# Expert tiles of a mixture-of-experts layer taken in pairs, with one more wait ahead of the stores

## Chip, cores and metric

The kernel runs on one core of one Trainium2 chip. The metric is device time in microseconds (us), the median of three runs. A core has the engines TensorE (PE), VectorE (DVE), ScalarE (ACT), GpSimd (POOL) and SyncE (SP), each with its own queue of instructions, which wait for each other through semaphores. SP, ACT and POOL issue DMA transfers.

## The reference

One decoder block in float32 over 16 sequences of 128 tokens, width 256: a gated mix of linear and windowed attention, a cross-attention, and a feed-forward layer with 32 routed experts (hidden width 128, four per token) and a shared one. Each of the three is followed by a residual sum and a layer norm. What the change touches is the routed part:

```python
x = _layernorm(x + _L0_attn_ref(x, ...), axis=-1)
x = _layernorm(x + _L0_xattn_ref(x, ctx_1024, ctx_1024, ...), axis=-1)
x = _layernorm(x + _L0_ffn_ref(x, ...), axis=-1)

# in _L0_ffn_ref, tokens: 2048 x 256
topk_idx, topk_w = _route(tokens, router_weight, router_bias)   # 4 of 32 experts, weights sum to 2.5
gate_vals = jax.nn.silu(jnp.einsum('th,eih->tei', tokens, gate_w))
up_vals = jnp.einsum('th,eih->tei', tokens, up_w)
expert_out = jnp.einsum('tei,ehi->teh', gate_vals * up_vals, down_w)
sel = jnp.take_along_axis(expert_out, topk_idx[:, :, None], axis=1)
mixed = (sel * topk_w[:, :, None]).sum(1)
return mixed + shared
```

## The kernel before

Float32 matmuls are made of three float16 ones (high x high, high x low, low x high). The routing stage writes every token's row four times to a table in DRAM, `x_rows`, sorted by expert: GpSimd issues 64 indirect scatters (L1390). A row carries the token's 256 values as high and low halves, the row of `y_rows` where its result belongs, and its weight. `expert_layer` then works through tiles of 128 rows of that table. The first NE = 32 tiles are the first tile of each expert ("by expert"); the others, up to NT = 95, hold what an expert has beyond its first 128 rows and are taken from a table that VectorE works out on the chip ("by table").

Each engine runs one loop over steps i, and in step i does the parts of several tiles, each part with a lag:

- SP gathers tile n from `x_rows` into one of G = 15 buffers `xg` (L2077). It waits until the tile 15 before has been used.
- PE, in this order in each step: the gate and up products of tile i-3 (L2251 by expert, 12 matmuls of 128 columns; L2282 by table, 6 of 256), for table tiles the transpose of the hidden block of tile i-5 (L2292), the four transposes of tile i (L2300), and the down product of tile i-7 or i-8 (L2311, three matmuls of 256 columns).
- ACT: copies the transposed tile to `gT` (L2118), rounds the hidden block to `eh_hi` (L2123, L2127), takes the silu (L2132).
- DVE: result to one of YO = 8 buffers `yo` (L2191 by expert, times the weight; L2193 by table), the index column to `ix` (L2197), `eh_lo` (L2201), and the hidden block `eh` (L2210, L2213).
- POOL: stores the result's 128 rows to `y_rows` with an indirect DMA (L2093). It waits for the result (`yo_r`) and the index (`ix_r`).

A product's bank in PSUM is one of three for gate and up (banks 0 to 2), one of two for down (3, 4), one of three for the transposes (5 to 7), where the transposed hidden block shares the bank. Order of work is written out by hand, with lags `L_...`. Behind the last tile SP waits until all stores have landed, reads `y_rows` back, and POOL, DVE, PE and ACT sum the four results of each token, add the residual and norm (L2084 to L2142, L2317 on).

The shared expert's products (L1919, L1766) and sums run just ahead of this on PE, ACT and DVE, while the last scatters are issued.

Of the kernel before, what the change touches and what calls it, by code (L numbers as in the profile page):

```python
# [35 lines left out]
LATE_PADS = {8: (16, 24), 15: (24, 32)}  # L36
PAD_PARTS = 16
ROUTE_SCALE = 2.5
NT = NE + NB * TOPK - 1
# [1922 lines left out]
def expert_layer(nc, c, st, consts, out):  # L1962
# [34 lines left out]
    with ExitStack() as before_tail:  # L1997
        def s3t(name, shape, dt=F32):
            return before_tail.enter_context(nc.sbuf_tensor(name, shape, dt))

        ix = s3t("ix", [P, IX, 1], U32)
        yo = c.front[:, 8 * D:8 * D + 2 * YO * D].bitcast(F32).rearrange("p (q d) -> p q d", q=YO)
        gT = s3t("gT", [P, U, 2, KT, P], F16)
        eg = c.front[:, 8 * D + 2 * YO * D:8 * D + 2 * YO * D + 2 * U * EI].bitcast(F32).rearrange("p (u w) -> p u w", u=U)
        eh = s3t("eh", [P, U, EI])
        eh_hi = s3t("eh_hi", [P, U, EI], F16)
        eh_lo = s3t("eh_lo", [P, U, EI], F16)

    words = c.xT[:].rearrange("p n s k t -> p (n s k t)").bitcast(U32)
    xg = words[:, 0:G * RW].rearrange("p (g w) -> p g w", g=G)  # L2010
# [14 lines left out]
    dn_ps, yo_r = sem("dn_ps"), sem("yo_r")  # L2025
    stored = [sem(f"stored{k}") for k in range(YO)]
# [12 lines left out]
    def xg_word(dt, q, w):  # L2039
        return xg[:, q, D + w:D + w + 1].bitcast(dt)  # L2040
# [4 lines left out]
    def by_expert(n):  # L2045
        return live(n, NE)

    def by_table(n):
        return NE <= n < NT

# [3 lines left out]
    def on_sync(sp, read_up_to, pad_rows):  # L2054
# [4 lines left out]
        for n in range(NT):  # L2059
# [10 lines left out]
            if n < G:  # L2070
# [6 lines left out]
            sp.dma_start(xg[:, n % G], c.x_rows[bass.ds(rows[n % REGS] if n >= NE else rows[n], P), :]).then_inc(gathered[n % G], 16)  # L2077

        for q in range(YO):
            sp.wait_ge(stored[q], 16 * len(range(q, NT, YO)))  # L2080
# [29 lines left out]
    def on_scalar(act):  # L2110
        def tile(i, s, h):
            n = i - L_GT
            if live(n, NT):
                act.wait_ge(gt_ps, n + 1)
                wait(act, gu_ps, n - U + 1)
                if by_table(n - L_TR):
                    act.wait_ge(ehlo_r, n - L_TR + 1)
                act.activation(gT[:, n % U], GT_BANK[n % len(GT_BANK)], ACT.Copy).then_inc(gt_r, 1)  # L2118
            for n in due(i, L_HI):
                wait(act, dn_ps, n - U + 1)  # L2120
                if by_expert(n):
                    act.wait_ge(eh_r, n + 1)
                    act.activation(eh_hi[:, n % U], eh[:, n % U], ACT.Copy).then_inc(ehhi_r, 1)  # L2123
                else:
                    act.wait_ge(tr_ps, n - NE + 1)
                    act.wait_ge(gt_ps, min(n + L_TR + 1, NT))
                    act.activation(eh_hi[:, n % U], TR_BANK[(n + L_TR) % len(TR_BANK)], ACT.Copy).then_inc(ehhi_r, 1)  # L2127
            n = i - L_SILU
            if live(n, NT):
                act.wait_ge(gu_ps, n + 1)  # L2130
                wait(act, eh_r, n - U + 1)
                act.activation(eg[:, n % U], GU_BANK[n % len(GU_BANK)][:, 0:EI], ACT.Silu).then_inc(eg_r, 1)  # L2132

        unrolled(LAG3, tile, NT)
# [46 lines left out]
    def on_vector(dve):  # L2181
        def tile(i, s, h):
# [4 lines left out]
            for n in due(i, L_YO):  # L2187
                dve.wait_ge(dn_ps, n + 1)
                wait(dve, stored[n % YO], 16 * (n // YO))
# [5 lines left out]
            if live(n, NT):  # L2195
                dve.wait_ge(gathered[n % G], 16 * (n // G + 1))
                dve.tensor_copy(ix[:, n % IX], xg_word(U32, n % G, 0)).then_inc(ix_r, 1)  # L2197
            for n in due(i, L_HI):
                dve.wait_ge(ehhi_r, n + 1)
                wait(dve, dn_ps, n - U + 1)  # L2200
                dve.tensor_tensor(eh_lo[:, n % U], eh[:, n % U] if by_expert(n) else TR_BANK[(n + L_TR) % len(TR_BANK)], eh_hi[:, n % U], ALU.subtract).then_inc(ehlo_r, 1)  # L2201
            n = i - L_SILU
            if live(n, NT):
                dve.wait_ge(eg_r, n + 1)
                if by_expert(n - U):
                    dve.wait_ge(ehlo_r, n - U + 1)
                elif by_table(n - U):
                    dve.wait_ge(tr_ps, n - U - NE + 1)
# [169 lines left out]
```

## Time and profile before

| | |
|---|---|
| time, median of 3 runs | 769.81 us (769.65 to 773.45) |
| span of the profiled execution | 771.7 us; no other time of that execution is given, it lies 1.9 us over the median and inside the runs |
| busy: PE, PE weight loads | 602.3 us (78%), 489.9 us |
| busy: DVE, ACT, POOL | 517.8 (67%), 484.5 (63%), 474.2 us (61%) |
| routed experts, first transposes to last store | 549.0 to 728.4 us |
| mean granted TensorE clock | 0.93 of full speed |

All times in the rows are microseconds from the start of the span of one profiled execution, unless marked ns. A line L2093 is a line of the kernel. In a timeline, [2.30 <-PE bank L2311] means that the engine sat idle for 2.30 us before this instruction and what released it; `issue` and `remote` stand for nothing that the profile shows. The start of a matmul is recorded, its end is modelled, and neither says when its semaphore was seen. The page cuts the span into 40 slices of 19.3 us.

### The profile page before, as it was taken

How to read it: one execution, taken by the hardware profiler on the slowest of the kernel's cores; microseconds unless marked ns; L12 is line 12 of the kernel's file. 1: busy time of each engine (PE TensorE's matmuls, PEld its weight loads, DVE VectorE, ACT ScalarE, POOL GpSimd, SP SyncE). 2: the span in 40 equal slices, each digit the busy share in tenths (PEclk: the TensorE clock that was granted, in tenths of full speed). 3: DMA queues.
4: the chain of work that ended last, by engine and by line, in shares of the span. 5: the costliest groups of instructions: out<-in, count | busy, mean ns of one | idle time of the engine just before them, and what ended most of it. 6: DMA issues, size and time to landing. Idle time of an engine off the chain costs nothing.

```text
span 771.7 us, 24579 instructions
## 1 busy us (share of the span) xinstructions
PE 602.3 (78%) x8258; PEld 489.9 (63%) x8258; DVE 517.8 (67%) x2067; ACT 484.5 (63%) x1325; POOL 474.2 (61%) x622
## 2 busy tenths in 40 slices
PE   2899999999997568888778877563787777777383
PEld 1678989888886546566556655452776666566262
DVE  3988999988885236999999765452554545454374
ACT  3889999998997337777777654511455555454122
POOL 4758999999898713448667534542055555455583
PEclk9999999999998769999999868767999999999788
DMA  9310000001000022345554522347443454442193
GB/s 294 107 27 3 3 2 3 3 15 50 2 3 2 1 70 71 104 151 159 176 166 145 180 89 70 103 147 217 134 122 110 110 157 140 131 135 77 51 360 145
DMA packets 53641, 77.81 MB, mean 101 GB/s; under 512 B 8456, under 2 KB 42512, under 8 KB 52880
## 3 DMA queue, kind: packets, MB, share of 16 engines
q1 hardware_dynamic: 42768, 56.50, 25.1%
q0 software_dynamic: 7632, 16.87, 6.1%
q10 hardware_dynamic: 3120, 2.88, 1.1%
q8 instruction: 69, 1.13, 0.6%
q14 instruction: 52, 0.43, 0.2%
HBM read 48.62 MB, written 27.49 MB: 99 GB/s over the span
## 4 chain that ended last, share of the span: by engine, by line
PE 25%; DVE 15%; issue 11%; another core or an unknown queue 4%; ACT 4%; POOL 3%; DMA 1%; DVEq 0%; ACTq 0%; POOLq 0%; SPq 0%
PE bank L2311 6%; PE bank L2282 4%; DVE mnx L1541 3%; PE bank L2300 2%; PE bank L1766 2%; PE bank L1838 2%; PE bank L2251 2%; PE bank L2292 1%; PE bank L1919 1%; PE bank L1841 1%; DVE eh L2213 1%; PE bank L1815 1%; POOL ya L2101 1%; DVE we_lo L1581 1%
## 5 line engine op out<-in xcount | busy, mean ns | idle before, releaser
L2093 POOL DMA_INDIRECT y_rows<-front,ix x95 | 93.5, 984 | 106.8 <-DVE ix L2197 82.6
L566 ACT ACTIVATE sc<-sc,mn 128x128 f32<-128x128 f32 x256 | 82.5, 416 | 2.2 <-DVE mn L785 2.2
L1390 POOL DMA_INDIRECT x_rows<-rows,slot_ix x64 | 64.8, 1012 | 21.3 <-issue 13.2
L2118 ACT ACTIVATE gT<-bank 128x512 f16<-128x512 f16 x95 | 56.4, 595 | 29.5 <-DVE eh_lo L2201 12.6
L785 DVE CUSTOM_DVE_ANT_0 sc<-bank,rel 128x128 f32<-128x128 f32 x256 | 57.6, 285 | 0.8 <-issue 0.5
L2193 DVE COPY front<-bank 128x256 f32<-128x256 f32 x63 | 26.4, 419 | 43.5 <-PE bank L2311 43.2
L794 DVE TENSOR_TENSOR pT_lo<-bank,pT_hi 128x512 f16<-128x512 f32 x64 | 43.1, 675 | 5.1 <-ACT pT_hi L573 5.0
L1455 ACT ACTIVATE pT<-bank 128x512 f32<-128x512 f32 x64 | 33.9, 597 | 15.3 <-PE bank L1841 13.0
L969 PE MATMUL bank<-hT,w_hi 128*128 128x128 f16 x384 | 42.4, 224 | 1.2 <-POOL hT L376 0.9
L1541 DVE TENSOR_REDUCE mnx<-bank 128x4 f32<-128x512 f32 x64 | 39.7, 682 | 5.3 <-PE bank L1815 5.2
L1766 PE MATMUL bank<-w_hi,front 128*128 128x256 f16 x120 | 26.4, 322 | 19.3 <-DVE front L1707 19.3
L573 ACT ACTIVATE pT_hi<-bank 128x512 f16<-128x512 f32 x64 | 38.5, 603 | 4.5 <-PE bank L928 4.2
L2127 ACT ACTIVATE eh_hi<-bank 128x128 f16<-128x128 f32 x63 | 17.3, 274 | 37.5 <-PE bank L2311 36.8
L2282 PE MATMUL bank<-we_hi,gT 128*128 x252 | 37.9, 273 | 3.1 <-issue 2.2
L928 PE MATMUL bank<-ident,sc 128*128 128x128 f32 x256 | 39.4, 276 | 1.1 <-DVE k_lo L775 1.1
L2292 PE MATMUL bank<-ident,eh 128*128 128x128 f32 x63 | 17.8, 283 | 26.6 <-DVE eh L2213 25.8
L2300 PE MATMUL bank<-ident,hT 128*128 128x128 f16 x380 | 37.1, 219 | 1.6 <-DVE front L2191 0.7
L1497 ACT ACTIVATE front<-bank 128x256 f32<-128x256 f32 x16 | 6.0, 383 | 50.5 <-PE bank L1919 26.2
L1364 POOL TENSOR_TENSOR we_lo<-east,we_hi 128x256 f16<-128x256 f32 x48 | 31.2, 681 | 7.7 <-ACT we_hi L1423 7.4
L1372 POOL TENSOR_SCALAR xvar<-xmv 128x1 f32<-128x1 f32 x16 | 3.6, 226 | 52.4 <-DVE xmv L1605 52.4
L1838 PE MATMUL bank<-front 32*128 32x128 f16 x768 | 32.1, 228 | 2.7 <-issue 2.4
L2191 DVE TENSOR_SCALAR front<-bank,hT 128x256 f32<-128x256 f32 x32 | 15.3, 480 | 27.0 <-remote 17.0
(318 smaller groups left out, 2403.4 us busy)
## 6 DMA issues: line engine op xcount, KB each, us to landing
east<-in_experts SPq DMA_DIRECT2D x32, 384.0 KB
hT<-x_rows SPq DMA_DIRECT2D x95, 129.0 KB
rows<-xhl SPq DMA_DIRECT2D x16, 512.0 KB, 3.8
hT<-y_rows SPq DMA_DIRECT2D x16, 512.0 KB, 5.3
x_rows<-pad_block SPq DMA_DIRECT2D x32, 129.0 KB, 2.9
wst<-in_wcat SPq DMA_DIRECT2D x8, 256.0 KB, 6.8
front<-in_ctx_t SPq DMA_DIRECT2D x16, 128.0 KB, 2.9
out<-fin ACTq DMA_DIRECT2D x16, 128.0 KB, 5.0
```

Source lines behind the costliest of these rows:

```text
L566: done = act.activation(sc[:, g, j], sc[:, g, j], ACT.Exp, bias=mn[:, n % 2, g, j:j + 1], scale=-1.0)
L785: dve.tensor_tensor_reduce(out=sc[:, g, j], in0=sc_bank[g][:, j * P:(j + 1) * P], in1=rel[:, g, j], scale=-1.0, scalar=-NEG, op0=ALU.add, ...
L794: dve.tensor_tensor(pT_lo[:, g % 2], pT_bank[g][:].rearrange("p (h k) -> p h k", h=GH), pT_hi[:, g % 2], ALU.subtract).then_inc(pT_rd[g], 1)
L969: last = pe.matmul(room[u][:, m * P:(m + 1) * P], w[:, k, col + m * P:col + (m + 1) * P], hT[:, n, hp, k], start=t == 0 and not bias, stop ...
L1390: pool.indirect_dma_start(shared.x_rows, bass.IndirectOffsetOnAxis(ap=slot_ix[:, n, k:k + 1], axis=0), rows4[:, q, k], None).then_inc(shar ...
L1541: dve.tensor_reduce(mnx[:, n % 2, g], sc_bank[g][:].rearrange("p (h k) -> p h k", h=GH), AX_X, ALU.min).then_inc(xmn_r[g], 1)
L1838: pe.matmul(scT_bank[j][:, at], kk[r, s, m, b], qq[r, s, m], start=t == 0, stop=False)
L2093: pool.indirect_dma_start(c.y_rows, bass.IndirectOffsetOnAxis(ap=ix[:, n % IX], axis=0), yo[:, n % YO], None, bounds_check=NDEST - 1, oob_ ...
L2118: act.activation(gT[:, n % U], GT_BANK[n % len(GT_BANK)], ACT.Copy).then_inc(gt_r, 1)
L2282: done = pe.matmul(GU_BANK[n % len(GU_BANK)][:, 0:2 * EI].rearrange("p (m w) -> p m w", m=2), gT[:, n % U, x_, k], E[y_][k][:, :, bass.ds( ...
L2300: done = pe.transpose(GT_BANK[n % len(GT_BANK)][:, part, k], xg.bitcast(F16)[:, n % G, (part * KT + k) * P:(part * KT + k + 1) * P], c.ide ...
L2311: done = pe.matmul(DN_BANK[n % 2][:, 0:D].rearrange("p (h w) -> p h w", h=2), H[x_][:, n % U], E[y_][KT][:, :, bass.ds(e, EI)], start=t == ...
```

## The change

All engines work on pairs of tiles: a step is one pair, NPAIR = 48, so NT rises from 95 to 96. Each instruction of ACT and DVE and each semaphore covers a pair where it can; matmuls and stores stay one per tile. Two banks of PSUM serve each kind: gate and up 0 and 1, down 3 and 4, transposes 5 and 6, transposed hidden blocks 2 and 7 (bank 2 also the table's). Buffers are counted in pairs: U 6 to 3, G 15 to 7, IX 20 to 12, YO 8 to 4. The index and the weight are copied together to `ix`, which moves into `front`. SP waits for `gt_ps` and `ix_r` of seven pairs before instead of for results. POOL no longer waits for `ix_r`; for every second pair (n even) it waits for `gt_ps`, the transposes of a pair that is six (by expert) or seven (by table) steps newer. One transfer of padding rows is issued one tile sooner.

```diff
-LATE_PADS = {8: (16, 24), 15: (24, 32)}
+LATE_PADS = {8: (16, 24), 14: (24, 32)}
-NT = NE + NB * TOPK - 1
+NT = NE + NB * TOPK
...
-    U = 6
-    G = 15
-    IX = 20
-    YO = 8
+    NPAIR, NEPAIR = NT // 2, NE // 2
+    U = 3
+    G = 7
+    IX = 12
+    YO = 4
-    L_IX = 2
-    L_GT, L_GU, L_SILU, L_TR = 2, 3, 4, 5
-    L_HI, L_DN, L_YO = (5, 6), (7, 8), (8, 9)
+    L_GT, L_GU, L_SILU, L_TR = 1, 2, 3, 4
+    L_HI, L_DN, L_YO = (4, 5), (5, 6), (6, 7)
...
-    TAB_BANK = banks[4]
-    GT_BANK = [b[:].bitcast(F16)[:, 0:2 * D].rearrange("p (s k t) -> p s k t", s=2, k=KT) for b in banks[5:8]]
-    TR_BANK = [b[:, D:D + P] for b in banks[5:8]]
-    GU_BANK, DN_BANK = banks[0:3], banks[3:5]
+    TAB_BANK = banks[2]
+    GT_BANK = [b[:].bitcast(F16).rearrange("p (h s k t) -> p h s k t", h=2, s=2, k=KT) for b in banks[5:7]]
+    GU_BANK = [b[:].rearrange("p (h m w) -> p h m w", h=2, m=2) for b in banks[0:2]]
+    TR_BANK = [b[:, 0:2 * P].rearrange("p (h t) -> p h t", h=2) for b in (banks[2], banks[7])]
+    DN_BANK = [b[:].rearrange("p (h d) -> p h d", h=2) for b in banks[3:5]]
...
-            if by_expert(n - G):
-                sp.wait_ge(yo_r, n - G + 1)
-            elif by_table(n - G):
-                sp.wait_ge(eh_r, n - G + 1)
-                sp.wait_ge(ix_r, n - G + 1)
+            wait(sp, gt_ps, p - G + 1)
+            wait(sp, ix_r, p - G + 1)
...
-        for n in range(NT):
+        for n in range(NPAIR):
             pool.wait_ge(yo_r, n + 1)
-            pool.wait_ge(ix_r, n + 1)
-            pool.indirect_dma_start(c.y_rows, bass.IndirectOffsetOnAxis(ap=ix[:, n % IX], axis=0),
-                                    yo[:, n % YO], None, bounds_check=NDEST - 1, oob_is_err=False).then_inc(stored[n % YO], 16)
+            if n % 2 == 0:
+                pool.wait_ge(gt_ps, min(n + L_DN[by_table(n)] + 2, NPAIR))
+            for h in range(2):
+                pool.indirect_dma_start(c.y_rows, bass.IndirectOffsetOnAxis(ap=ix[:, n % IX, h, 0:1], axis=0),
+                                        yo[:, n % YO, h], None, bounds_check=NDEST - 1, oob_is_err=False).then_inc(stored[n % YO], 16)
...
-                act.activation(gT[:, n % U], GT_BANK[n % len(GT_BANK)], ACT.Copy).then_inc(gt_r, 1)
+                act.activation(gT[:, n % U], GT_BANK[n % 2], ACT.Copy).then_inc(gt_r, 1)
...
-                    dve.tensor_scalar(yo[:, n % YO], DN_BANK[n % 2][:, 0:D], xg_word(F32, n % G, 1), None, ALU.mult).then_inc(yo_r, 1)
+                    dve.tensor_scalar(yo[:, n % YO, 0], DN_BANK[n % 2][:, 0], row_weight(n, 0), None, ALU.mult).then_inc(yo_half, 1)
+                    dve.tensor_scalar(yo[:, n % YO, 1], DN_BANK[n % 2][:, 1], row_weight(n, 1), None, ALU.mult).then_inc(yo_r, 1)
                 else:
-                    dve.tensor_copy(yo[:, n % YO], DN_BANK[n % 2][:, 0:D]).then_inc(yo_r, 1)
-            n = i - L_IX
+                    dve.tensor_copy(yo[:, n % YO], DN_BANK[n % 2]).then_inc(yo_r, 1)
+            n = i - L_GT
...
-                dve.tensor_copy(ix[:, n % IX], xg_word(U32, n % G, 0)).then_inc(ix_r, 1)
+                wait(dve, stored[n % YO], 32 * ((n - IX) // YO + 1))
+                dve.tensor_copy(ix[:, n % IX], xg[:, n % G, :, D:D + 2]).then_inc(ix_r, 1)
...
-                wait(pe, eh_r, n - len(GU_BANK) + 1)
+                wait(pe, eh_r, n - 1)
+                for q in range(2):
+                    e, o, x = owners[2 * n + q], GU_BANK[n % 2][:, q], gT[:, n % U, q]
...
             n = i - L_TR
             if by_table(n):
+                if n == NEPAIR:
+                    shared_done(banks[7])
+                    pe.wait_ge(tab_ready, 2)
+                if by_table(n - 2):
+                    pe.wait_ge(ehlo_r, n - 1)
                 pe.wait_ge(eh_r, n + 1)
-                pe.transpose(TR_BANK[i % len(TR_BANK)], eh[:, n % U], ident[:]).then_inc(tr_ps, 1)
+                for q in range(2):
+                    done = pe.transpose(TR_BANK[n % 2][:, q], eh[:, n % U, q], ident[:])
+                done.then_inc(tr_ps, 1)
```

## Rows read from the trace of the kernel before

**Rows 1.** The page: span, and granted clock in 40 slices.

```profile
span 771.7 us, 24579 instructions
...
PEclk9999999999998769999999868767999999999788
```

**Rows 2.** The chain of waits in order of time: start, length, what.

```profile
717.49 1.84 PE bank L2311 x3
...
724.79 2.08 DMA y_rows<-front,ix
```

**Rows 3.** Timeline at the end of the experts: start, length, engine, instruction.

```profile
711.93 0.39 PE L2300 MATMUL bank<-ident,hT 128*128 128x128 f16 x4
...
727.37 0.98 POOL L2093 DMA_INDIRECT y_rows<-front,ix  x1 [0.30 <-issue]
```

**Rows 4.** Waits, 557.9 to 719: total, times, longest, in us.

```profile
POOL y_rows L2093 <- DVE ix L2197: 82.6, 28, 29.9
DVE front L2193 <- PE bank L2311: 41.7, 20, 2.4
```

**Rows 5.** Timeline, one period with table tiles.

```profile
638.94 0.98 POOL L2093 DMA_INDIRECT y_rows<-front,ix  x1 [2.10 <-DVE ix L2197]
...
639.41 0.27 PE L2311 MATMUL bank<-we_lo,eh_hi 128*128 x1
...
639.81 0.41 DVE L2193 COPY front<-bank 128x256 f32<-128x256 f32 x1
...
640.73 0.27 PE L2311 MATMUL bank<-we_lo,eh_hi 128*128 x1
...
641.52 0.98 POOL L2093 DMA_INDIRECT y_rows<-front,ix  x1 [0.30 <-issue]
...
642.59 0.38 PE L2282 MATMUL bank<-we_lo,gT 128*128 x2
643.39 0.42 DVE L2193 COPY front<-bank 128x256 f32<-128x256 f32 x1 [2.30 <-PE bank L2311]
...
644.59 0.98 POOL L2093 DMA_INDIRECT y_rows<-front,ix  x1 [2.08 <-DVE ix L2197]
```

**Rows 6.** Timeline in the routing stage, eight scatters in a row.

```profile
521.42 0.28 PE L1919 MATMUL bank<-hT,w_hi 128*128 128x128 f16 x2
...
527.05 0.96 POOL L1390 DMA_INDIRECT x_rows<-rows,slot_ix  x1 [0.30 <-issue]
530.15 0.38 ACT L1497 ACTIVATE front<-bank 128x256 f32<-128x256 f32 x1 [7.25 <-remote]
```

**Rows 7.** Timeline, a hold with expert-major tiles.

```profile
584.98 0.98 POOL L2093 DMA_INDIRECT y_rows<-front,ix  x1 [0.30 <-issue]
...
586.01 0.23 PE L2251 MATMUL bank<-gT,we_lo 128*128 128x128 f16 x1 [0.50 <-issue]
...
586.83 0.48 DVE L2191 TENSOR_SCALAR front<-bank,hT 128x256 f32<-128x256 f32 x1 [2.87 <-remote]
```

**Rows 8.** Timeline, the one burst of four stores.

```profile
604.90 0.98 POOL L2093 DMA_INDIRECT y_rows<-front,ix  x1 [2.04 <-DVE ix L2197]
...
609.02 0.98 POOL L2093 DMA_INDIRECT y_rows<-front,ix  x1 [0.56 <-issue]
...
610.86 0.48 DVE L2191 TENSOR_SCALAR front<-bank,hT 128x256 f32<-128x256 f32 x1 [2.29 <-PE bank L2311]
...
612.13 0.98 POOL L2093 DMA_INDIRECT y_rows<-front,ix  x1 [2.12 <-DVE ix L2197]
```

**Rows 9.** Busy time by engine, clock, DMA in one window.

```profile
604.00:719.00 115.00, 86.05 (x855) 72.55 (x855) 59.41 (x253) 59.80 (x187) 61.03 (x62) 1.00 0.42 124
```

**Rows 10.** Groups of instructions by line and form: busy, mean ns, idle before.

```profile
L1712 DVE TENSOR_TENSOR xs<-bank,xs 128x512 f32<-128x512 f32 x1 | 0.7, 691 | 1.7 <-PE bank L1766 1.7
```

**Rows 11.** Timeline, the first transposes and the first store.

```profile
549.04 0.61 PE L2300 MATMUL bank<-ident,hT 128*128 128x128 f16 x8
...
557.92 1.00 POOL L2093 DMA_INDIRECT y_rows<-front,ix  x1 [29.91 <-DVE ix L2197]
```

More of the change, by code:

```diff
@@ L2244, in on_tensor, with pair_step @@
     def on_tensor(pe, shared_done):
-        def products(o, lhs, rhs, tiles, width):
-            for m in range(tiles):
-                t = 0
-                for x_, y_ in ((0, 0), (0, 1), (1, 0)):
-                    for k in range(KT):
-                        done = pe.matmul(o[:, m * width:(m + 1) * width], lhs(x_, k, m), rhs(y_, k, m),
-                                         start=t == 0, stop=t == 5)
-                        t += 1
-            return done
         owners = [e * EI for e in range(NE)]
-        def tile(i, s, h):
+        def pair_step(i, s, h):
             if i == L_GU + 1:
@@ L2269, in tile @@
                         skip_runtime_bounds_check_because="the table's values are at most (NE - 1) * EI")
                     owners.extend(values)
-                e = owners[n]
                 pe.wait_ge(gt_r, n + 1)
-                wait(pe, eh_r, n - len(GU_BANK) + 1)
-                if by_expert(n):
-                    products(GU_BANK[n % len(GU_BANK)], lambda s_, k, m: E[s_][k][:, m, bass.ds(e, EI)], lambda s_, k, m: gT[:, n % U, s_, k], 2, P
-                             ).then_inc(gu_ps, 1)
-                else:
-                    t = 0
-                    for x_, y_ in ((0, 0), (1, 0), (0, 1)):
-                        for k in range(KT):
-                            done = pe.matmul(GU_BANK[n % len(GU_BANK)][:, 0:2 * EI].rearrange("p (m w) -> p m w", m=2), gT[:, n % U, x_, k],
-                                             E[y_][k][:, :, bass.ds(e, EI)], start=t == 0, stop=t == 5)
-                            t += 1
-                    done.then_inc(gu_ps, 1)
@@ L2286, in tile @@
-            wait(pe, gt_r, min(i - len(GT_BANK) + 1, NT))
-            if by_table(i - len(TR_BANK) - L_TR):
-                pe.wait_ge(ehlo_r, i - len(TR_BANK) - L_TR + 1)
+                wait(pe, eh_r, n - 1)
+                for q in range(2):
+                    e, o, x = owners[2 * n + q], GU_BANK[n % 2][:, q], gT[:, n % U, q]
+                    if by_expert(n):
+                        for m in range(2):
+                            t = 0
+                            for x_, y_ in ((0, 0), (0, 1), (1, 0)):
+                                for k in range(KT):
+                                    done = pe.matmul(o[:, m], E[x_][k][:, m, bass.ds(e, EI)], x[:, y_, k], start=t == 0, stop=t == 5)
+                                    t += 1
+                    else:
+                        t = 0
+                        for x_, y_ in ((0, 0), (1, 0), (0, 1)):
+                            for k in range(KT):
+                                done = pe.matmul(o, x[:, x_, k], E[y_][k][:, :, bass.ds(e, EI)], start=t == 0, stop=t == 5)
+                                t += 1
@@ L2293, in tile @@
+                done.then_inc(tr_ps, 1)
             n = i
-            if live(n, NT):
-                pe.wait_ge(gathered[n % G], 16 * (n // G + 1))
-                if n < len(GT_BANK):
-                    shared_done(banks[5 + n])
-                for part in range(2):
-                    for k in range(KT):
-                        done = pe.transpose(GT_BANK[n % len(GT_BANK)][:, part, k], xg.bitcast(F16)[:, n % G, (part * KT + k) * P:(part * KT + k + 1) * P],
-                                            c.ident16[:])
+            if live(n, NPAIR):
+                pe.wait_ge(gathered[n % G], 32 * (n // G + 1))
+                wait(pe, gt_r, n - 1)
+                for q in range(2):
+                    for part in range(2):
+                        for k in range(KT):
+                            done = pe.transpose(GT_BANK[n % 2][:, q, part, k],
+                                                xg.bitcast(F16)[:, n % G, q, (part * KT + k) * P:(part * KT + k + 1) * P], c.ident16[:])
@@ L2307, in tile @@
                 wait(pe, yo_r, n - 1)
-                if n == 1:
-                    pe.wait_ge(tab_ready, 2)
-                for t, (x_, y_) in enumerate(((0, 0), (1, 0), (0, 1))):
-                    done = pe.matmul(DN_BANK[n % 2][:, 0:D].rearrange("p (h w) -> p h w", h=2), H[x_][:, n % U], E[y_][KT][:, :, bass.ds(e, EI)],
-                                     start=t == 0, stop=t == 2)
+                for q in range(2):
+                    e = owners[2 * n + q]
+                    for t, (x_, y_) in enumerate(((0, 0), (1, 0), (0, 1))):
+                        done = pe.matmul(DN_BANK[n % 2][:, q].rearrange("p (h w) -> p h w", h=2), H[x_][:, n % U, q], E[y_][KT][:, :, bass.ds(e, EI)],
+                                         start=t == 0, stop=t == 2)
                 done.then_inc(dn_ps, 1)
-        unrolled(LAG3, tile, NT)
+        unrolled(LAG3, pair_step, NPAIR)
         for n in range(NB):
```

85 lines of the change are left out of this document (42 added, 43 removed).

## The prediction

> **What bounds the kernel now.** I read the page first, its busy times (PE 78% of the span, the others less) and its slices [rows 1]: the span is 771.7 us and no engine is at its limit. The chain of waits in order of time [rows 2] says where the end is made: the expert layer's products up to about 718, the last stores to y_rows and their landing, the closing sums. All that the change touches lies between 549 and the last store, which starts at 727.37 [rows 3]; 771.7 - 727.4 = 44.3 us follow that it leaves alone. So I forecast the start of the last store.
>
> The waits inside that stretch [rows 4] show three engines waiting for each other: GpSimd 82.6 us for a new result (29.9 of it before the first store), VectorE 41.7 us for the down product (L2311), and TensorE in turn for their results. A ring of waits names no cause, so I read one period in order of time [rows 5]. Undisturbed, TensorE ends a tile's down product at 639.41 and the next at 640.73: 1.31 us per tile, the sum of its own matmuls (ten 0.11 apart, four transposes half of that). GpSimd starts three stores from 638.94 to 641.52: 1.29 us each, back to back. Then all stop. The down product recorded at 640.73 reaches VectorE at 643.39, 2.66 us later, where the one before it (639.41 to 639.81) took 0.40. TensorE's records run on to 642.97, so it issued work whose completion nobody saw. From the release to the next store, at 644.59, it is another 1.20 us (the copy's 0.42, then GpSimd's waits). The period is 644.59 - 638.94 = 5.65 us for three stores, 1.88 per tile instead of 1.31.
>
> Two other places tie this to back-to-back indirect transfers, not to the experts' ring. In the routing stage the last of eight scatters in a row, 1.27 us apart, starts at 527.05; ScalarE gets a product of TensorE, whose last record is at 521.42, only at 530.15, 3.1 us after the last scatter started [rows 6]. And with expert-major tiles TensorE itself crawls during a third store: two matmuls in a row, one of them at 586.01, stand 0.5 us after the end of the last, with nothing that the profile shows in their way [rows 7]. I call this the **hold**: completions of TensorE come late from about the second store of a burst on, and are out some 1.85 us after its last store has started (643.39 - 641.52 = 1.87 in rows 5, 586.83 - 584.98 = 1.85 in rows 7). A burst of k stores then has a period of 1.29 (k-1) + 1.85 + 1.2: 5.63 for three, as seen. A burst of four stands in the trace too [rows 8]: 604.90 to 612.13, 7.23 us, released 1.84 after the fourth; 6.97 if its one gap of 0.56 were 0.30.
>
> **The change part by part.**
>
> *Pairs.* The same matmuls and stores, one tile more (96 for 95). ScalarE and VectorE get fewer, wider instructions. Both are busy only half of the stretch (TensorE three quarters, with its clock granted in full) [rows 9], so what they save is worth nothing by itself. But the copy of a result stands between the release and the next burst: by the 128x512 row it takes 0.69 where 0.42 stood, 0.27 later; for an expert pair two scalings of 0.48 [rows 7] stand there, 0.5 later [rows 10]. The merged index copy and the earlier gathers (SP now waits for transposes of seven pairs before, not for a result) lie under gathers that no engine waits for in rows 4: nothing. The cover is 14 tiles deep, over 20 us at 1.81; only a gather slower than that would show.
>
> *Depth.* Lags are about the same in steps, but a step is now two tiles, so the pipeline is twice as deep in time, and VectorE's and ScalarE's results for the next steps exist before a hold begins. TensorE needs 2 x 2.62 = 5.24 us of issue per burst of four (table tiles). It can issue through most of the hold, as it did up to 642.97 in rows 5, so the stores stay the bound.
>
> *The extra wait.* Behind it in GpSimd's queue stand all later stores, and behind those VectorE (a ring of four pairs of results), the last landing and the closing sums. It lets the stores of an even pair n go only after the transposes of the pair six (experts) or seven steps on. The down product of pair n+1 follows those by six matmuls, 0.66 us, and is recorded just when the burst's first store starts. In rows 5 the product recorded 0.47 after the first store came through, the one 1.79 after it was held. So both pairs are ready and bursts are four stores long. The wait itself ends early enough to add nothing in table pairs, since both completions are released together.
>
> *Period of four.* 3 x 1.29 + 1.85 + 1.2 = 6.92; with the wider copy 7.2 (table), 7.4 (experts). Rows 8 give 6.97 + 0.27 = 7.24, and I take 7.24 and 7.5. Bounds: below, a release 0.3 earlier (6.9 and 7.1); above, the release comes later as the burst grows, as the 3.1 for eight in rows 6 allows, by 0.5 (7.7 and 8.0). I stay near rows 8, the nearest case.
>
> *Start.* Work of TensorE from its first transposes at 549.04 [rows 11] to those of pair 6: seven pairs of transposes at 0.44 are 3.1, five pairs of products at 1.34 are 6.7, a down product 0.7, the table's matmul 0.5, about 1.0 for the first gT, 0.7 to GpSimd. First burst at 561.7, against 557.92 now. The fill runs without holds meanwhile.
>
> *Sum.* From pair 11 on the products beside the bursts are of table tiles: 5.5 bursts x 7.5 = 41.3, to 603.0. 14.5 x 7.24 = 105.0 bring pair 40 to 708.0, one more pair 42 to 715.2. From there no transposes are waited for, and twelve stores remain: 11 x 1.29 = 14.2, with one gap of 1.0 as a guess from the ends of holds. Last store at 730.4, now 727.37: the span grows by 3.0 us. The shorter time per tile in the middle (1.81 for 1.88 over some 60 tiles, 4 us) is paid back by a first store 3.8 us later and by 16 instead of 10 stores left when the last transpose is done, at 711.93 now [rows 3]. The profiled span is 1.9 us over the runs' median of 769.81, so the sum is 769.8 + 3.0 = 772.8. With the low periods the last store starts at 722 (time 764), with the high ones at 740 (783).
>
> A page bears on TensorE's part. The Trainium skill, "TensorE: Matmul & The Clock Gate", Architectural detail, gives its queue 64 instructions. Rows 5 agree: some 30 matmuls, each with a weight load, are recorded from the first held completion to 642.97. As an estimate from that page, expert matmuls at 0.064 us would run on for 32 x 0.064 = 2.0 us of a hold of 4.7, and TensorE would need 4.9 + 2.7 = 7.6 per burst, so 7.6 for 7.5 in 5.5 bursts: half a microsecond more in the sum.
>
> **The rivals.**
>
> 1. *Longer bursts are cheaper than I count* (chance 0.20): the next pair is ready sooner after the release, or bursts run on into it. For it: rows 8, where the release didn't grow from three to four. Against: the 1.20 us after the release in rows 5. Periods 6.7 and 6.9, last store near 720: time 762.
>
> 2. *There is no hold; the pause is the ring of waits* (0.08): the deeper pipeline removes it and TensorE sets 1.31 per tile. 60 tiles save up to 0.5 each: time 742. For it: rows 4. Against: rows 6, where no such ring exists. The Trainium skill, "SBUF — State Buffer", SBUF: two separate sides, says that TensorE waits for nobody there, which speaks for this rival; rows 6 and 7 show TensorE late while transfers are issued, so the trace doesn't bear it out.
>
> 3. *Slower: the second pair is caught by the hold* (0.12). If the product of pair n+1 completes later than between the 0.47 and 1.79 of rows 5, bursts stay at two stores. Two bursts of two are 2 x (1.29 + 1.85 + 1.2) = 8.7 in place of 7.3: 20 x 1.4 = 28 us more, time 801. That the wait is never last would have the same price.
>
> 4. *Slower: the hold grows with the burst* (0.18): 7.7 and 8.0, time 783.
>
> 5. *Slower: the clock falls* (0.07). In rows 1 it falls in slices 27 and 28, where rows 6 lie, not after a burst of four. If it fell to the lower level in half of the bursts, the 5.24 us of issue would be near 8.5 there: some 30 us, time 800.
>
> **How the numbers follow.** My sum has 0.35. Within 0.5% (3.9 us, about what a measurement of this kernel can tell from no change) lie most of it and a little of rivals 1 and 4: 0.35. Faster: rivals 1 and 2 and an edge of the sum, 0.30. Slower: rivals 3 to 5 less that share, 0.35. I predict **772.3**, the sum less half a microsecond, because the restart in rows 8 had two waits on GpSimd for each store, of which pairs keep one. The range is 760 to 788, from rival 1 to a little beyond rival 4; rival 2 and most of 3 and 5 lie outside, some 0.2.
>
> **What would show it.** Right: stores in groups of four, 1.29 apart, a group every 7.0 to 7.5 us; first store near 562, last near 730; over 3 us from a down product's record to its copy once in each group. Wrong: groups of two (rival 3); longer groups or periods under 6.9 (rival 1); 0.4 from product to copy throughout (rival 2); release over 2.2 us after the fourth store (rival 4); a clock below full between 560 and 720 (rival 5).

## The result, and the profile after

The kernel after takes 780.94 us in the median of four runs (778.98 to 783.48), beside 769.73 for the kernel before on the same chip: a ratio of 1.0125, 95% interval 1.009 to 1.016. It is slower by about 9.6 us by the ratio and by 11.2 by the medians; the prediction had 772.3, with a range of 760 to 788. The profiled execution took 778.98 us, the fastest of the four; a run takes some 1.8 us more than its span, so the profiled execution of before (span 771.7) must be its slowest run, 773.45, some 3.7 us over the median. The two profiles therefore show less of the difference than the medians do. Its page, span and granted clock in 40 slices (before: [rows 1]):

```profile
span 777.2 us, 23954 instructions
PEclk9999999999998759999999986876999999999787
```

The span grew by 5.5 us only, from 771.7. That is not the whole of it: the first transposes stand at 546.79 here and at 549.04 in [rows 11], though nothing ahead of them was changed. In kernels of this study whose code is the same up to there they stand anywhere from 546.3 to 552.4. So I measure the routed experts from their own first transposes to the start of the last store: 549.04 to 727.37 before, 178.3 us; 546.79 to 734.32 after, 187.5 us. The span's 5.5 us are these 9.2, less 2.25 for the earlier start and less 1.4 behind the last store.

The waits of after from 557.9 to 719, largest first (engine and line that waited, who released it, total us, times, longest; before: [rows 4]):

```profile
ACT gT L2117 <- remote: 54.6, 13, 5.4
POOL y_rows L2094 <- PE bank L2297: 49.7, 4, 36.5
DVE front L2191 <- remote: 42.5, 11, 4.3
ACT gT L2117 <- PE bank L2297: 36.9, 13, 5.4
```

The second row is the added wait, seen: L2297 are the transposes. It ends last four times only, 36.5 us at the start and 13.2 in three places later. One undisturbed period of table pairs in the timeline (start, duration, engine, line, operation, idle time before and its releaser; before: [rows 5]):

```profile
684.18 0.98 POOL L2094 DMA_INDIRECT y_rows<-front  x1 [2.38 <-DVE front L2191]
...
685.47 0.98 POOL L2094 DMA_INDIRECT y_rows<-front  x1 [0.30 <-issue]
...
686.76 0.98 POOL L2094 DMA_INDIRECT y_rows<-front  x1 [0.30 <-issue]
...
687.68 0.27 PE L2307 MATMUL bank<-we_lo,eh_hi 128*128 x1
...
688.05 0.98 POOL L2094 DMA_INDIRECT y_rows<-front  x1 [0.30 <-issue]
...
690.00 0.69 DVE L2191 COPY front<-bank 128x512 f32<-128x512 f32 x1 [3.57 <-remote]
...
691.46 0.98 POOL L2094 DMA_INDIRECT y_rows<-front  x1 [2.43 <-DVE front L2191]
```

Four stores 1.29 apart, the release 1.95 after the fourth started, the next burst 1.46 after the copy began: 7.28 us. The down product recorded at 687.68 is copied at 690.00, 2.32 later and not over 3 as the prediction said. Every burst of after is of this kind, 7.38 to 7.51 apart for experts and 7.07 to 7.33 for table pairs, apart from four: 11.30 at 612.47, 8.23 at 638.20, 7.68 at 653.68 and 8.26 at 668.69. (In the burst at 653.68 the second store starts 1.94 after the first; the others are 1.29 apart throughout.) The last twelve stores start at 720.14 without a gap.

The long cycle, GpSimd first, then ScalarE, then TensorE:

```profile
616.34 0.98 POOL L2094 DMA_INDIRECT y_rows<-front  x1 [0.30 <-issue]
623.77 0.98 POOL L2094 DMA_INDIRECT y_rows<-front  x1 [6.45 <-PE bank L2297]
```
```profile
618.23 1.02 ACT L2117 ACTIVATE gT<-bank 128x1024 f16<-128x1024 f16 x1 [5.40 <-remote]
619.15 0.38 ACT L2124 ACTIVATE eh_hi<-bank 128x256 f16<-128x256 f32 x1
619.42 0.39 ACT L2129 ACTIVATE front<-bank 128x256 f32<-128x256 f32 x1
619.68 1.04 ACT L2117 ACTIVATE gT<-bank 128x1024 f16<-128x1024 f16 x1
```
```profile
614.06 0.61 PE L2297 MATMUL bank<-ident,hT 128*128 128x128 f16 x8
614.51 0.60 PE L2276 MATMUL bank<-we_hi,gT 128*128 x4
...
616.03 0.61 PE L2297 MATMUL bank<-ident,hT 128*128 128x128 f16 x8
...
617.03 0.27 PE L2307 MATMUL bank<-we_lo,eh_hi 128*128 x1
620.79 0.61 PE L2276 MATMUL bank<-we_hi,gT 128*128 x4 [3.49 <-ACT gT L2117]
...
622.32 0.61 PE L2297 MATMUL bank<-ident,hT 128*128 128x128 f16 x8
```

Behind the transposes of 614.06 comes no down product: expert pair 15 was due a step earlier, table pair 16 is due a step later, because the lags L_DN are (5, 6). In each hold of a table burst TensorE can issue two steps and no third, since the third needs a gT made from transposes whose completion is held. Here three steps are needed before pairs 16 and 17 may be stored, so one of them, 620.79 to 622.9, runs after the release at 618.23.

The two cycles of 8.2 us are the clock. Busy time of each engine in three stretches of the first of them (length, PE, PEld, DVE, ACT, POOL, then the granted clock, DMA share, GB/s):

```profile
638.20:639.10 0.90, 0.00 (x0) 0.00 (x0) 0.90 (x4) 0.90 (x3) 0.90 (x1) 1.00 0.37 84
639.10:641.20 2.10, 2.04 (x11) 1.54 (x12) 1.34 (x5) 0.60 (x3) 1.49 (x3) 0.58 0.62 190
641.20:643.00 1.80, 1.80 (x15) 1.67 (x13) 0.00 (x0) 0.00 (x0) 1.50 (x2) 0.54 0.70 249
643.00:646.00 3.00, 3.00 (x34) 2.73 (x32) 1.48 (x5) 1.94 (x4) 0.06 (x1) 1.00 0.13 44
```

For some 3.4 us the clock stands at its lower level, 1.2 of 2.4 GHz. TensorE then doesn't get its two steps into the hold, and again the wait for the transposes is last. The page's slices of 19 us hide this. A third spell of 3.4 us, from 567.8, stands in an expert burst with a period of 7.43 and costs nothing.

As far as these profiles show, a spell costs time in a table burst only together with the extra wait. In the kernel without that wait (among the experiments below), the burst from 659.07 to 666.40, 7.33 us, is as long as its neighbours although the clock is at its lower level through the hold:

```profile
659.07 0.98 POOL L2092 DMA_INDIRECT y_rows<-front  x1 [2.36 <-DVE front L2189]
...
660.60:663.90 3.30, 3.30 (x22) 2.65 (x20) 0.70 (x3) 0.00 (x0) 2.69 (x3) 0.50 0.78 226
...
666.40 0.98 POOL L2092 DMA_INDIRECT y_rows<-front  x1 [2.48 <-DVE front L2189]
```

The same holds there for a spell at 704.9 (period 7.30), with the wait one step older for one at 652.2 (7.35), and with halves and equal lags without the wait for one at 668.4 (7.11).

### The profile page after: what moved, and what is told of

It reads as the page before. It is cut to its first block, busy times and chain, and to the rows that moved or that the text cites. A ratio compares the mean times of both kernels' runs of the same rounds, so it can differ in the third digit from the quotient of the medians.

```text
span 777.2 us, 23954 instructions
## 1 busy us (share of the span) xinstructions
PE 604.6 (78%) x8272; PEld 494.0 (64%) x8272; DVE 504.1 (65%) x1927; ACT 466.3 (60%) x1184; POOL 476.5 (61%) x623
## 4 chain that ended last, share of the span: by engine, by line
PE 19%; DVE 14%; issue 11%; ACT 7%; another core or an unknown queue 7%; POOL 5%; DMA 1%; ACTq 0%; DVEq 0%; POOLq 0%; SPq 0%
PE bank L2276 5%; PE bank L1766 2%; DVE mnx L1541 2%; PE bank L2307 2%; PE bank L1919 2%; PE bank L2297 1%; ACT gT L2117 1%; POOL y_rows L2094 1%; PE bank L1838 1%; DVE we_lo L1581 1%; ACT eh_hi L2124 1%; PE bank L2270 1%; DMA y_rows<-front 1%; POOL ya L2102 1%
## 5 line engine op out<-in xcount | busy, mean ns | idle before, releaser
L2094 POOL DMA_INDIRECT y_rows<-front x96 | 95.3, 993 | 116.2 <-PE bank L2297 49.7
L2117 ACT ACTIVATE gT<-bank 128x1024 f16<-128x1024 f16 x48 | 49.2, 1027 | 96.8 <-remote 54.6
L1390 POOL DMA_INDIRECT x_rows<-rows,slot_ix x64 | 65.3, 1020 | 20.7 <-issue 13.2
L2276 PE MATMUL bank<-we_hi,gT 128*128 x256 | 39.9, 278 | 24.3 <-ACT gT L2117 17.9
L2191 DVE COPY front<-bank 128x512 f32<-128x512 f32 x32 | 22.0, 688 | 55.2 <-remote 45.4
L2276 PEld LDWEIGHTS bank<-we_hi,gT 128*128 128x128 f16 x256 | 24.3, 99 | 31.8 <-issue 28.9
L2297 PE MATMUL bank<-ident,hT 128*128 128x128 f16 x384 | 31.2, 225 | 1.9 <-issue 1.9
L952 PE MATMUL bank<-w_hi,hT 128*128 128x256 f16 (+1 forms) x128 | 31.8, 331 | 0.3 <-DVE vlin L737 0.3
L2137 ACT ACTIVATE fin<-bank,fshift,frstd 128x256 f32<-128x256 f32 x16 | 9.0, 564 | 37.9 <-DVE fshift L2240 28.2
```

The costliest lines, as they stand in the source:

```text
L1390: pool.indirect_dma_start(shared.x_rows, bass.IndirectOffsetOnAxis(ap=slot_ix[:, n, k:k + 1], axis=0), rows4[:, q, k], None).then_inc(shar ...
L2117: act.activation(gT[:, n % U], GT_BANK[n % 2], ACT.Copy).then_inc(gt_r, 1)
L2276: done = pe.matmul(o, x[:, x_, k], E[y_][k][:, :, bass.ds(e, EI)], start=t == 0, stop=t == 5)
L2297: done = pe.transpose(GT_BANK[n % 2][:, q, part, k], xg.bitcast(F16)[:, n % G, q, (part * KT + k) * P:(part * KT + k + 1) * P], c.ident16[:])
```

## The experiments

Ratios are to the kernel before on the same chip, in brackets the 95% interval; they need not be the ratio of the two medians. Times of different chips don't compare: the kernel before took 769.7 to 775.3 us. The length is from the first transposes to the start of the last store in the one profiled execution. That execution can lie at an edge: among the runs of its kernel it was the slowest with halves, with halves and equal lags without the wait, and with short lags, and near the slowest without the wait (780.61 in 773.71 to 781.91).

| kernel | time, us | ratio | length, us |
|---|---|---|---|
| before | 769.7 to 775.3 | 1 | 178.3 |
| after | 780.94 | 1.0125 (1.009 to 1.016) | 187.5 |
| after, again | 781.10 | 1.0148 (1.011 to 1.019) | 189.0 |
| no extra wait | 779.47 | 1.0037 (1.001 to 1.007) | 185.6 |
| extra wait one step older | 780.62 | 1.0066 (1.003 to 1.010) | 185.7 |
| equal lags | 776.13 | 1.0085 (1.006 to 1.011) | 184.3 |
| results by halves | 776.21 | 1.0063 (1.003 to 1.009) | 181.9 |
| halves and equal lags | 774.90 | 0.9984 (0.996 to 1.001) | 180.3 |
| the same, no extra wait | 774.15 | 0.9989 (0.997 to 1.001) | 179.0 |
| short lags, halves, no wait | 785.45 | 1.0131 (1.009 to 1.017) | 197.5 |
| rows twice as long | 785.76, one run | | 186.2 |
| after, plain stores by GpSimd | 727.89, one run | | 130.5 |
| after, plain stores by ScalarE | 726.29, one run | | 132.3 |
| before, plain stores | 725.44, one run | | 129.2 |

**Is the hold real?** The indirect stores were replaced by plain ones of the same tiles.

```diff
-                pool.indirect_dma_start(c.y_rows, bass.IndirectOffsetOnAxis(ap=ix[:, n % IX, h, 0:1], axis=0),
-                                        yo[:, n % YO, h], None, ...).then_inc(stored[n % YO], 16)
+                r = (2 * n + h) * P % NDEST
+                pool.dma_start(c.y_rows[r:r + P, :], yo[:, n % YO, h]).then_inc(stored[n % YO], 16)
```

> The kernel after with each indirect store replaced by a plain store of the same tile to fixed rows, still started by GpSimd on its own queue; the rows' places are left out, so y_rows is in tile order. Theory 1, the hold belongs to GpSimd's making of the transfer's descriptors, one for each row: a plain store has rows too, and if GpSimd still takes about 1 us for each, the pauses of TensorE's completions stay (over 3 us once in each burst); if the plain store takes GpSimd much less, they go and the stretch from the first to the last store is 36 pairs by 2.62 = some 130 us instead of 174: time about 740. Rival, the pauses are the pipeline's own ring of waits: they stay whatever a store costs GpSimd, time 775 or more.

The second form puts the same two transfers on ScalarE's queue, behind its silu, and takes GpSimd's loop out:

> The kernel after with each indirect store replaced by a plain store of the same tile to fixed rows, started by ScalarE at the end of the step in which VectorE writes the result, and with GpSimd idle until the closing sums (no extra wait either); the rows' places are left out. Theory 1, GpSimd's work on the indirect stores holds TensorE's completions: with the same bytes stored and GpSimd idle there is no product that comes out over 1.5 us after its record, TensorE sets the pace of 2.62 to 2.9 us per pair, and the last store starts near 555 + 48 x 2.75 = 687: time 730 to 745. Rival a, the bytes of the stores or the gathers beside them hold TensorE's completions: pauses stay, time 765 or more. Rival b, the ring of waits makes the pauses: the same 765 or more.

And the kernel before with `pool.dma_start` in place of its indirect store:

> The kernel before (single tiles) with each indirect store replaced by a plain store of the same tile to fixed rows, started by GpSimd; the rows' places are left out. Theory: the pauses of single tiles are the same hold, so they go here too, and the kernel before becomes as fast as the kernel after with plain stores (727.9) within about 5 us: 95 tiles at 1.31 to 1.4, some 725 to 735. Rival: the single-tile ring of waits makes pauses of its own that pairs removed: 740 to 765.

All three take 725 to 728 us, the second some 4 us less than the lower end expected. With plain stores on GpSimd in the kernel after, in order of time:

```profile
634.05 0.27 PE L2307 MATMUL bank<-we_lo,eh_hi 128*128 x1
...
634.20 2.21 POOL L2095 DMA_DIRECT2D y_rows<-front  x4 [1.81 <-PE bank L2297]
...
634.36 0.69 DVE L2191 COPY front<-bank 128x512 f32<-128x512 f32 x1 [1.01 <-PE bank L2307]
```

And the kernel before with them:

```profile
644.00 0.27 PE L2310 MATMUL bank<-we_lo,eh_hi 128*128 x1
...
644.31 0.42 DVE L2192 COPY front<-bank 128x256 f32<-128x256 f32 x1 [0.37 <-PE bank L2310]
...
645.31 0.27 PE L2310 MATMUL bank<-we_lo,eh_hi 128*128 x1
...
645.62 0.42 DVE L2192 COPY front<-bank 128x256 f32<-128x256 f32 x1 [0.37 <-PE bank L2310]
```

Product to copy is 0.31 us, tile after tile 1.31, as the prediction added up from TensorE's own matmuls. The pauses are thus the indirect stores', not the ring of waits. By the lengths they cost some 49 us in the kernel before and 57 in the kernel after; by the times, one run each, 50 and 53. Without them pairs and single tiles are about equally long, 130.5 (one tile more) and 129.2: pairs as such bring nothing where TensorE is the bound. My 740 for the GpSimd form was too high. It rests on 130 us from the first to the last store, and "36 pairs by 2.62" is 94, so that sum doesn't hold; measured are 117.1 (565.61 to 682.69).

**Bytes or rows?**

```diff
-                                        yo[:, n % YO, h], None, ...
+                                        yo[:, n % YO].rearrange("p h d -> p (h d)"), None, ...
```

> The kernel after with every stored row twice as long (2 KB instead of 1 KB, both tiles' results of the pair in each store, into a y_rows of twice the width of which the sums read the first half; the second tile of a pair is so stored with the first one's values): the same count of rows and of indirect stores, twice the bytes. Theory 1, the hold goes with GpSimd's making of descriptors, one for each row: the same release 1.85 us after the last store's start and the same periods of 7.2 and 7.45, time within 3 us of the kernel after. Rival, it goes with the bytes in flight: the release comes later by about half of the 1.85 or more, the periods are over 8, time over 795.

```profile
685.64 0.99 POOL L2094 DMA_INDIRECT y_rows<-front  x1 [0.30 <-issue]
...
687.59 0.69 DVE L2191 COPY front<-bank 128x512 f32<-128x512 f32 x1 [3.58 <-remote]
```

The release is 1.95 after the last store, as with 1 KB rows, and periods are 7.2 to 7.3. Doubling the bytes changed neither. The 785.76 is outside the 3 us expected, but the layer's length of 186.2 isn't: most of the rest lies ahead of the layer (first transposes at 552.42) and in reading the wider y_rows back.

**Does the extra wait make bursts of four?** First it is taken out:

```diff
-            if n % 2 == 0:
-                pool.wait_ge(gt_ps, min(n + L_DN[by_table(n)] + 2, NPAIR))
```

> The kernel after without its extra wait on GpSimd (the stores of every pair go as soon as the pair's result is ready). Theory 1, the wait is what makes bursts of four: without it the second pair's down product, not yet out when the first pair is stored, is caught by the hold, bursts have two stores and a period of 1.29 + 1.85 + 1.2 = 4.3 us for two tiles instead of 7.3 for four; over some 20 groups that is up to 28 us more, 780 + 28 = about 808, and more than 790 in any case. Theory 2 (rival), the wait only costs: TensorE is ahead enough that two pairs are ready after each release anyway, bursts stay four stores long, the first store starts about 2.6 us earlier and the cycle of 11.3 us at 612 to 624, in which GpSimd waits for the transposes of one more step, loses its 4 us: 774 to 776.

Then it is kept with `+ 1` in place of `+ 2`:

> The kernel after with its extra wait one step older (transposes of the pair six steps on for experts, seven for the table, as count: one less than in the kernel after). Theory 1, the extra transposes are there so that the second pair's down product is out before the burst: with a wait one step older only the first pair's product is out, bursts are two stores long, about 805, as with no wait. Theory 2 (rival), the down product of the second pair was issued before the hold anyway and comes through during the first store: bursts of four, and the long cycle at 612 to 624 shrinks from 11.3 to about 7.5 because the transposes it needs were issued before the hold: 775 to 777.

Theory 1 fell in both. GpSimd around the change of lags, without the wait:

```profile
615.88 0.98 POOL L2092 DMA_INDIRECT y_rows<-front  x1 [2.54 <-DVE front L2187]
617.16 0.98 POOL L2092 DMA_INDIRECT y_rows<-front  x1 [0.30 <-DVE front L2187]
618.45 0.98 POOL L2092 DMA_INDIRECT y_rows<-front  x1 [0.30 <-issue]
619.74 0.98 POOL L2092 DMA_INDIRECT y_rows<-front  x1 [0.30 <-issue]
625.36 0.98 POOL L2092 DMA_INDIRECT y_rows<-front  x1 [4.63 <-DVE front L2189]
626.64 0.99 POOL L2092 DMA_INDIRECT y_rows<-front  x1 [0.30 <-issue]
629.70 0.98 POOL L2092 DMA_INDIRECT y_rows<-front  x1 [2.06 <-DVE front L2189]
```

Bursts are of four from the first on, with one of two at the change of lags. There 9.48 + 4.34 = 13.8 us go by for six stores, where six regular ones take 11.0: the lags cost 2.8 us by themselves, 4.0 with the wait. The burst of two has a period of 4.34. The prediction's formula gives that to the hundredth (1.29 + 1.85 + 1.2), but by luck: the copy of this release starts at 628.23, 1.59 after the second store, and the next store another 1.47 later, because the copy is the wide one. A hold shorter by 0.26 and a copy longer by 0.27 cancel. With the wait one step older it is the same, 9.46 and 4.36; that the long cycle would shrink to 7.5 was wrong, since the step without a down product stays. Without the wait the first store comes 12.6 after the first transposes, not 13.5. The layer's length shows 1.9 us for the wait (3.4 against the second profile of after). The first store comes 0.9 sooner without it and the change of lags costs 1.8 less up to the next burst, while the seven expert periods are 0.9 longer (7.54 to 7.62); behind that the same 64 stores take 110.5 us in both, one with a burst of two and longer regular periods, the other with the two spells of the clock. The ratios, 1.0125 or 1.0148 against 1.0037, make it 6.8 or 8.6 us, each give or take 3.7, from different chips; what exactly it costs stays open between these.

**After again, equal lags, halves**, on one chip:

> The kernel after, unchanged, beside the other kernels of this group and the kernel before on the same chip, to have its ratio under the same conditions. Theory: 1.0125 of before again (1.009 to 1.016). Rival: part of it was this one chip's, and the ratio is under 1.009.

It is 1.0148, inside the interval expected.

```diff
-    L_HI, L_DN, L_YO = (4, 5), (5, 6), (6, 7)
+    L_HI, L_DN, L_YO = (5, 5), (6, 6), (7, 7)
```

> The kernel after with expert pairs on the lags of table pairs (down product 6 steps after the transposes, result 7), so that the step without a down product at the change of lags, pairs 15 and 16, is gone. Theory 1: the cycle of 11.3 us at 612 to 624 is that step, which TensorE can't issue inside the hold; it becomes 7.4, a gain of 4, and the start pays one step of 2.6 for it, so 1 to 1.5 us less than the kernel after. Rival: the long cycle comes from TensorE's register loads for the table of owners, or from the first table products, and stays; then the later start alone counts: 2.6 us more than the kernel after.

```diff
-            pool.wait_ge(yo_r, n + 1)
+            pool.wait_ge(yo_half, n + 1)
...
+                if h == 1:
+                    pool.wait_ge(yo_r, n + 1)
...
-                    dve.tensor_copy(yo[:, n % YO], DN_BANK[n % 2]).then_inc(yo_r, 1)
+                    dve.tensor_copy(yo[:, n % YO, 0], DN_BANK[n % 2][:, 0]).then_inc(yo_half, 1)
+                    dve.tensor_copy(yo[:, n % YO, 1], DN_BANK[n % 2][:, 1]).then_inc(yo_r, 1)
```

> The kernel after with the table pairs' result copied in two halves of 128x256, each with its own semaphore, and with the first store of every pair waiting for the first half alone (experts too, whose two scalings exist already). Theory 1: what stands between the release and the next burst sets the period, so 0.69 becomes 0.42 in 16 bursts of table pairs and one scaling of 0.48 goes from 8 bursts of expert pairs: 16 x 0.27 + 8 x 0.48 = 8 us less than the kernel after, periods 7.2 to 6.95 and 7.45 to 7.0. Rival a: GpSimd waits at that point for the transposes (the extra wait), which come no earlier: under 2 us less. Rival b: the 1.2 us is GpSimd's own time to start after any wait, in which the second half was hidden: no change.

With equal lags the cycle at the change is 8.09 us with the clock at its lower level in it, no longer 11.3 (13.0 in the second profile of after and 12.9 with halves, at the lower clock too). The layer is 3 to 5 us shorter and the ratio 0.0063 lower, 4.9 us, more than the 1 to 1.5 expected. Of the 3.2 us against the first profile of after, the first store takes back 2.0 by coming later, the two bursts around the change give 3.4, and the table pairs behind them 1.7, because no spell of the clock fell there in this execution; the last part belongs to that execution, not to the edit. GpSimd and VectorE with halves:

```profile
686.90 0.99 POOL L2096 DMA_INDIRECT y_rows<-front  x1 [0.30 <-issue]
...
688.89 0.42 DVE L2193 COPY front<-bank 128x256 f32<-128x256 f32 x1 [3.29 <-remote]
...
689.23 0.41 DVE L2194 COPY front<-bank 128x256 f32<-128x256 f32 x1
...
690.09 0.98 POOL L2096 DMA_INDIRECT y_rows<-front  x1 [2.20 <-DVE front L2194]
```

From the start of the copy to the store it is 1.20 us, not 1.46: the width of that one instruction is paid in each period. Table periods are 6.87 to 7.06, expert ones 6.99 to 7.29. Measured gain 6.5 us (1.0148 to 1.0063), expected 8.

**Together**, and with TensorE's results needed within one step:

> The kernel after with both earlier edits: the results handed over by halves, and experts on the lags of the table pairs. Theory: the two costs are separate (one stands in each period, one once at the change of lags), so their gains add: halves took the ratio from 1.0148 to 1.0063, equal lags to 1.0085, together 1.000 (0.997 to 1.003), some 770. Rival: with shorter periods TensorE becomes the bound somewhere (periods stay at 7.2 where the lags are longer), and the ratio stays above 1.004.

> As the kernel with both edits, and without the extra wait on GpSimd. Theory: bursts are four stores long without it too (as they were in the kernel after without it), so it only holds back the first burst by about 0.9 us and costs GpSimd nothing after; ratio 0.998 to 1.000, at most 1 to 2 us better than with it. Rival: with faster handing over the first store of a pair goes before the second pair's product is out, bursts of two appear, each costing 1.3 us: ratio over 1.004.

```diff
-    L_HI, L_DN, L_YO = (4, 5), (5, 6), (6, 7)
+    L_HI, L_DN, L_YO = (4, 4), (5, 5), (6, 6)
```

> As the last one, but with the table pairs on the lags of the experts (down product 5 steps after the transposes, result 6) instead of the other way about: no step without a down product either, and the first store 2.6 us earlier. Now a table pair's transposed result has to go through ScalarE and VectorE and back in one step. Theory: that chain of about 1.1 us after each release still ends before the second store of a burst brings the next hold, bursts stay four stores long, and the time is 2 to 2.6 us less than with the long lags: ratio 0.995 to 0.998. Rival: the second pair's product misses the gap, bursts of two with a period of 4.1 us: 16 groups more or about 20 us, ratio over 1.02.

The gains add: 0.9984 where 1.000 was expected. Without the wait it is 0.9989, no difference. That is the kernel before's time, not better. The short lags failed in the way of their rival, by bursts of two, but at about half its price: 1.0131, not over 1.02. Around one of the bursts of two:

```profile
702.70 0.98 POOL L2094 DMA_INDIRECT y_rows<-front  x1 [2.43 <-DVE front L2192]
...
703.99 0.99 POOL L2094 DMA_INDIRECT y_rows<-front  x1 [0.30 <-issue]
...
705.56 0.42 DVE L2191 COPY front<-bank 128x256 f32<-128x256 f32 x1 [0.57 <-PE bank L2308]
...
706.76 0.98 POOL L2094 DMA_INDIRECT y_rows<-front  x1 [1.78 <-DVE front L2192]
```

The release is 1.57 after the second store. A burst of four (8.3 to 8.5) is followed by one or two bursts of two, 4.1 long, or 4.7 and more with the lower clock: 12.5 us for six stores, where bursts of four alone take 10.7. So pairs alone don't keep bursts at four; one step less between a table pair's transposes and its down product is enough to lose it. That it is the chain of the transposed hidden block that comes too late was argued beforehand and not shown apart from this.

## Why the prediction was right or wrong

**The hold, the pace: right.** Rival 2 (no hold) is refuted by the plain stores. With 0.27 for the copy, 1.29 (k-1) + 1.85 + 1.2 holds for bursts of four: 7.24 and 7.5 forecast, 7.07 to 7.33 and 7.38 to 7.51 measured. The 1.85 is not a constant, though: the first copy starts mostly 1.57 to 1.65 after the last store of a burst of two, 1.80 to 1.95 after one of three, and in after 1.74 to 1.99 after one of four. It grows by 0.1 where rival 4 had 0.5, and not the other way, so rivals 1 and 4 are both out. Experts kept their period through seven cycles, not 5.5: 0.3 us.

**The extra wait: wrong in its reason.** I had it make the bursts of four; pairs with these lags make them without it. Rival 3 gave a wait that is never last the price of bursts of two, 28 us; with no wait at all the kernel is not slower but faster.

**"The wait itself ends early enough to add nothing": the step that failed.** It is true of a regular period and false where TensorE is late by one step: at the change of lags, where the wait ends last after 6.45 us, and in the two spells of the clock. The sum had no term for the change of lags either, that is, for a step of TensorE without a down product. The cycle there costs 11.30 - 7.24 = 4.1 us, most of the miss; with the wait gone 2.8 are left, with equal lags it is 8.09 long, at the lower clock.

**The clock, rival 5: half right.** It falls, though not in half of the bursts but in three spells of some 3.4 us ahead of 728 in this execution, of which two cost 1.0 each, and these through the extra wait: where it is missing or one step older, the four spells seen in table bursts cost nothing. The prediction's reading of [rows 1] was short, too: the clock is below full there in slices 13 to 15 and 23 to 28, not in 27 and 28 alone. The sum had 0 for it, the rival 30.

**The ends.** The first burst came 13.5 after the first transposes, not 12.7 (561.7 - 549.04): 0.9 more, as much as the extra wait costs there. The drain of twelve stores had no gap: 1.0 less.

Added up: 4.1 + 2.0 + 0.4 (the 7.68) + 0.9 - 1.0 = 6.4, less 0.2 in the regular periods, is the 6.2 by which the layer's length, 187.53, exceeds the forecast one, 730.4 - 549.04 = 181.36. Against the last store's time, 734.32 for 730.4, only 3.9 show, since the layer began 2.25 early. The median, 780.94, lies 8.6 over the forecast: these 6.2, then 0.5 that I took off the sum because a pair keeps one wait where two tiles had two, and some 2.0 within the scatter of executions. No run shows that 0.5: from the copy's start to the next store it is 1.46 with a copy of 0.69 and was 1.20 with one of 0.42, the same 0.77 behind it.

The Trainium skill, "TensorE: Matmul & The Clock Gate", Architectural detail, gives TensorE's queue 64 instructions, from which I had estimated 7.6 for an expert burst. The periods of 7.38 to 7.51 don't bear out the 7.6. TensorE does stop in the hold of an expert burst: in the one at 590.05 its matmuls, 0.055 apart until then and not the 0.064 of my estimate, stand apart by gaps of 0.27 to 0.38 from 593.9 on, and the second step's transposes come at 595.86, with the release. The next store doesn't wait for them. In table bursts both steps are recorded ahead of the release at full clock, but for the last matmuls.

**Where the expected gain went.** Table pairs do run at 1.81 us per tile for 1.88. Against the kernel before, the first store comes 4.6 us later (13.5 against 8.9 after the first transposes), twelve stores instead of seven are left for an undisturbed drain at 1.29, and 6.1 us go at the change of lags and to the clock.

## What to carry to other kernels

When an engine's completions come through only between bursts of another's work, count what must be done between them: a 128x512 copy there costs in each period, and a step that must be issued in the next gap costs the whole chain. A wait that is free in the steady state is to be costed again wherever the pipeline changes its lags or an engine falls one step behind; here it is also what turned a spell of the lower clock into lost time. And to learn what a ring of waits hides, replace the suspected transfer by a plain one: one run showed some 50 us that no change of lags or of the handing over reached.

## What the runs showed of the hardware

- While indirect stores are started back to back by GpSimd, products of TensorE reach the other engines late: some 1.6 us after the last start of two stores, 1.9 after that of three or four. Plain stores of the same bytes, from GpSimd (0.54 us of its time each, 0.98 for an indirect one) or from ScalarE, leave 0.31 us from product to copy in the rows above. Rows of twice the length change nothing. Which part of an indirect transfer does it was not separated.
- The clock can fall to its lower level for some 3.4 us in the midst of a stretch that is regular otherwise. TensorE had been idle for 1.85 us up to 639.16, just before it fell, and for 1.94 up to 685.15, where it did not fall. In kernels with bursts of four there were from none to five such spells, none in the kernel before ahead of 720 in this stretch; halves with equal lags had none in its profile either.
- The same code reached the routed experts at 546.3 to 552.4 us in the profiled executions of different kernels: a span of one execution carries up to 6 us that aren't the change's.
